# The front of the first layer by halves of the tiles, with the casts of the mask handed out anew

### What is the reference?

```python
h = h - h.mean(axis=-1, keepdims=True)
h = h / max(norm(h), 1e-12)
k, q = h @ w_k, h @ w_q                       # 64 -> 8
a = adj * softmax(k @ q.T / sqrt(8), axis=-1)
a = a / a.sum(axis=-1, keepdims=True)         # 2048 x 2048
result = (a + (a @ a) / 2 + ((a @ a) @ (a @ a)) / 6) @ h
x = x + result
```

### Which lines change?

`x` is laid out by partition on the host, so that a partition's rows are contiguous, and it comes in two halves of 8 tiles; the output leaves in the same layout. The first layer's means, norms and features are computed by halves. The squares are taken by ScalarE (`square`), which no longer casts tile 1 at the beginning, and which also makes `wk_rep`, `wq_rep`, `idb` and `less`. TensorE turns, replicates and subtracts by halves in the new order, and runs some filling matmuls (`fill_with_parts`). GpSimd waits for the features of both halves before it casts, and it casts tiles 14 and 15 in place of 9 and 11; ScalarE casts 9 and 11 instead, and casts its last tile, 13, between exponentials of the first chunk. Five small weight arrays are loaded behind the adjacency on SyncE's queue and no longer ahead of the front on ScalarE's.

```diff
-CAST = {"g": (0, 2, 5, 6, 7, 9, 11), "v": (3, 4), "a": (1, 8, 10, 12, 13, 14, 15)}
-HIDDEN = (1, 3, 4, 8, 10, 12, 13, 14, 15)
+CAST = {"g": (0, 2, 5, 6, 7, 14, 15), "v": (3, 4), "a": (1, 8, 9, 10, 11, 12, 13)}
+HIDDEN = (1, 3, 4, 8, 9, 10, 11, 12, 13)
 MASKS = [(c, j) for c in range(NC) for j in range(T) if j not in HIDDEN]
-AFTER = [(c, j) for c in range(2, NC) for j in HIDDEN if c == NC - 1 or j >= T - 4]
+AFTER = [(c, j) for c in range(2, NC) for j in HIDDEN if c == NC - 1 or j >= T - 6]
 HALF = N // 2
+ROUNDS = [(0, 0), (1, 0), (0, 1), (1, 1)]
...
+        ur = rounded[0][:, :].bitcast(F32).rearrange("p (t f) -> p t f", t=T)
+        sq_2 = rounded[1][:, :].bitcast(F32).rearrange("p (t f) -> p t f", t=T)
...
-            sp.dma_start(xs[:, :, :], x.rearrange("(t p) f -> p t f", p=P)).then_inc(S["x_in"], 16)
+            sp.dma_start(xs[:, 0:HT, :], x[:, 0:HT, :]).then_inc(S["x_in"], 16)
+            sp.dma_start(xs[:, HT:T, :], x[:, HT:T, :]).then_inc(S["x_late"], 16)
             for j in range(T):
                 sp.dma_start(adj_stage[:, j, :], adj_t[j * P:(j + 1) * P, :]).then_inc(adj_in[j], 16)
+            for dst, src in ((w2_sb[0:D, 0:D], w2), (w2t_sb[:, :], w2_t), (a2_sb[:, :], a2),
+                             (w3_sb[0:D, :, :], w3.rearrange("(s k) f -> k s f", s=2)),
+                             (bias_sb[:, :], bias3.partition_broadcast(P))):
+                sp.dma_start(dst, src).then_inc(S["w_late"], 16)
             for q in range(NC):
                 sp.wait_ge(S["y_ready"], 2 * q + 2)
-                sp.dma_start(out.rearrange("(t p) f -> p t f", p=P)[:, q * TC:q * TC + TC, :],
+                sp.dma_start(out[:, q * TC:q * TC + TC, :],
                              xs[:, q * TC:q * TC + TC, :]).then_inc(S["out_done"], 16)
             sp.wait_ge(S["out_done"], 16 * NC)
-        W_IN = 16 * 9
+        W_IN, W_LATE = 16 * 4, 16 * 5
...
+            pool.wait_ge(S["feat_ready"], 1)
             for j in CAST["g"]:
                 pool.wait_ge(adj_in[j], 16)
                 nc.gpsimd.tensor_copy(mask8[:, j, :], adj_stage[:, j, :], saturate=False)\
...
+            for dst, src in ((idf[:, :], ident), (sel_sb[:, :], sel), (wkq[:, 0, :], w_k), (wkq[:, 1, :], w_q)):
                 act.dma_start(dst, src).then_inc(S["w_in"], 16)
+            nc.scalar.preload_act_table_set("sqrt_and_others")
+            def square(dst, src, h, ready):
+                act.wait_ge(S[ready], h + 1)
+                a = slice(h * HT, (h + 1) * HT)
+                nc.scalar.activation(dst[:, a, :], src[:, a, :], ACT.Square).then_inc(S["sq_ready"], 1)
+            def k_rounding(m, h):
+                if m == 0:
+                    act.wait_ge(S["rep_ready"], 2 * h + 1)
+                else:
+                    act.wait_ge(S["k_less"], 1 + ROUNDS.index((m - 1, h)))
+                dst = k_part if m == 2 else rounded[0]
+                nc.scalar.copy(dst[0:KP, h * HALF:(h + 1) * HALF].rearrange("p (b c) -> p b c", b=2),
+                               ps[0:KP, 2 * h:2 * h + 2, :]).then_inc(S["kpart_ready" if m == 2 else "k_rounded"], 1)
+            square(sq, xc, 0, "xc_ready")
+            square(sq, xc, 1, "xc_ready")
+            square(sq_2, ur, 0, "uc_ready")
+            square(sq_2, ur, 1, "uc_ready")
+            root("first_var", 1, st[:, 3, 0:HT], st[:, 2, 0:HT], "first_std")
+            act.wait_ge(S["w_in"], W_IN)
+            act.wait_ge(S["const_set"], 11)
+            nc.scalar.copy(wk_rep[0:D, :, :], wkq[:, 0:1, :].to_broadcast([D, 9, EMB]))
+            nc.scalar.copy(wq_rep[0:D, :, :], wkq[:, 1:2, :].to_broadcast([D, 9, EMB])).then_inc(S["wa_set"], 1)
+            transposed(0, (0, 1))
+            nc.scalar.copy(idb[:, :], idf[:, :])
+            for n in range(4):
+                last = nc.scalar.activation(less[0:KP, n, :], idf[0:KP, 0:KP], ACT.Copy, scale=sel_sb[0:KP, n:n + 1])
+            last.then_inc(S["less_set"], 1)
+            root("var_ready", 1, st[:, 3, HT:T], st[:, 2, HT:T], "std_ready")
+            k_rounding(0, 0)
+            transposed(0, (2, 3))
+            k_rounding(1, 0)
+            k_rounding(0, 1)
+            k_rounding(2, 0)
+            k_rounding(1, 1)
+            k_rounding(2, 1)
             nc.scalar.preload_act_table_set("exp_and_others")
-            for j in CAST["a"][1:]:
+            for j in CAST["a"][:-1]:
                 cast(j)
             act.wait_ge(S["mrow_ready"], 1)
             nc.scalar.copy(k_part[MROW:KM, 0:CH], ps[MROW:KM, 7, :]).then_inc(S["mrow_set"], 1)
             for j in range(T):
+                if j == 6:
+                    cast(CAST["a"][-1])
                 if j in CAST["g"]:
                     act.wait_ge(S["cast_g"], CAST["g"].index(j) + 1)
...
-            fill(8)
-            for steps, n in ((3, 4), (5, 4), (8, 4), (10, 4), (11, 3), (12, 3)):
+            fill(6)
+            for steps, n in ((2, 3), (4, 4), (6, 4), (9, 4), (12, 3)):
                 pe.wait_ge(S["step"], steps)
             pe.wait_ge(S["w_in"], W_IN)
+            pe.wait_ge(S["first_feat"], 1)
+            turn_features(0)
+            pe.wait_ge(S["wa_set"], 1)
+            replicate(0, 0)
+            replicate(1, 0)
             pe.wait_ge(S["feat_ready"], 1)
-            for g in range(NC):
...
-                    last.then_inc(S["rep_ready"], 1)
+            turn_features(1)
             pe.wait_ge(S["less_set"], 1)
-            for m in range(2):
...
-            pe.wait_ge(S["part_ready"], 4)
+            subtract(0, 0, 0)
+            replicate(0, 1)
+            subtract(1, 0, 0)
+            replicate(1, 1)
+            subtract(0, 1, 0)
+            subtract(0, 0, 1)
+            subtract(1, 1, 0)
+            subtract(1, 0, 1)
+            subtract(0, 1, 1)
+            subtract(1, 1, 1)
+            def fill_with_parts(bank, n):
+                for k in range(n):
+                    nc.tensor.matmul(ps[:, bank, :], rounded[0][0:KP, 0:P], rounded[0][0:KP, 0:CH], start=True, stop=True)
+            pe.wait_ge(S["kpart_ready"], 1)
+            fill_with_parts(0, 6)
+            pe.wait_ge(S["kpart_ready"], 2)
+            pe.wait_ge(S["part_ready"], 2)
...
                     group_max(m)
                 n = m - 8 - AHEAD
                 if n < 0:
+                    fill_with_parts(6, 1)
                     continue
...
+            def without_mean(dst, src, h, ready):
+                a = slice(h * HT, (h + 1) * HT)
+                step(dve.tensor_reduce(st[:, 0, a], src[:, a, :], X, ALU.add))
+                step(dve.tensor_scalar(st[:, 1, a], st[:, 0, a], -1.0 / D, None, ALU.mult))
+                dve.tensor_tensor(dst[:, a, :], src[:, a, :], over_features(st[:, 1, a], HT), ALU.add)\
+                    .then_inc(S[ready], 1)
+            def clipped(h):
+                a = slice(h * HT, (h + 1) * HT)
+                v.wait_ge(S["xc_ready"], h + 1)
+                step(dve.tensor_scalar(ur[:, a, :], xc[:, a, :], 0.0, None, ALU.max))
+                without_mean(ur, ur, h, "uc_ready")
+            def first_spread(h):
+                a = slice(h * HT, (h + 1) * HT)
+                v.wait_ge(S["sq_ready"], h + 1)
+                step(dve.tensor_reduce(st[:, 0, a], sq[:, a, :], X, ALU.add))
+                step(dve.tensor_scalar(st[:, 2, a], st[:, 0, a], 1.0 / D, LN_EPS, ALU.mult, ALU.add))
+                step(dve.reciprocal(st[:, 4, a], st[:, 2, a]))
+            def second_spread(h):
+                a = slice(h * HT, (h + 1) * HT)
+                v.wait_ge(S["sq_ready"], 3 + h)
+                step(dve.tensor_reduce(st[:, 0, a], sq_2[:, a, :], X, ALU.add))
+                step(dve.tensor_tensor(st[:, 0, a], st[:, 0, a], st[:, 4, a], ALU.mult))
+                step(dve.tensor_scalar(st[:, 0, a], st[:, 0, a], EPS0 * EPS0, None, ALU.max))
+                step(dve.reciprocal(st[:, 1, a], st[:, 0, a]))
+                dve.tensor_tensor(st[:, 2, a], st[:, 1, a], st[:, 4, a], ALU.mult)\
+                    .then_inc(S["var_ready" if h else "first_var"], 1)
+            def features_0(h):
+                a = slice(h * HT, (h + 1) * HT)
+                v.wait_ge(S["std_ready" if h else "first_std"], 1)
+                v.wait_ge(S["uc_ready"], h + 1)
+                dve.tensor_tensor(h_feat[:, a, :], ur[:, a, :], over_features(st[:, 3, a], HT), ALU.mult)\
+                    .then_inc(S["feat_ready" if h else "first_feat"], 1)
+            def q_rounding(m, h):
+                if m == 0:
+                    v.wait_ge(S["rep_ready"], 2 * h + 2)
+                else:
+                    v.wait_ge(S["q_less"], 1 + ROUNDS.index((m - 1, h)))
+                dst = q_part if m == 2 else rounded[1]
+                dve.tensor_copy(dst[0:KP, h * HALF:(h + 1) * HALF].rearrange("p (b c) -> p b c", b=2),
+                                ps[0:KP, 4 + 2 * h:6 + 2 * h, :])\
+                    .then_inc(S["part_ready" if m == 2 else "q_rounded"], 1)
             v.wait_ge(S["x_in"], 16)
-            centre(xs[:, :, :])
```

(77 more changed lines are left out.)

### What does the profiler show before the change?

How to read it: one execution, slowest core, us unless ns; L and a number is a source line. 1 busy time by engine, 2 the same in 40 slices (tenths; PEclk the granted TensorE clock), 3 DMA queues, 4 the chain that set the end, 5 groups by cost and what they waited for, 6 DMA issues and landing times.

```text
span 537.5 us, 6092 instructions
## 1 busy us (share of the span) xinstructions
PE 450.5 (84%) x2309; PEld 210.2 (39%) x2314; DVE 376.9 (70%) x572; ACT 274.5 (51%) x317; POOL 160.8 (30%) x106
## 2 busy tenths in 40 slices
PE   4875879999999999833988898786687499999997
PEld 1321222233333334512555656564254312221597
DVE  5869895531101006677999999998999998678575
ACT  1367675623333111467677787725777284655310
POOL 7450555500000001236789888840000000000000
PEclk8598899999999999986899999999969899999999
DMA  8994000000000000000000000000000000000001
GB/s 286 403 423 190 1 0 1 0 1 0 1 0 1 0 1 0 1 1 0 1 1 0 1 1 1 0 1 1 1 0 1 0 0 1 2 0 2 0 1 40
DMA packets 7483, 18.37 MB, mean 34 GB/s; under 512 B 5280, under 2 KB 5408, under 8 KB 5408
## 3 DMA queue, kind: packets, MB, share of 16 engines
q1 hardware_dynamic: 6480, 17.83, 8.5%
q10 hardware_dynamic: 976, 0.17, 0.2%
HBM read 17.47 MB, written 0.52 MB: 33 GB/s over the span
## 4 chain that ended last, share of the span: by engine, by line
PE 48%; DVE 38%; ACT 5%; issue 4%; POOL 4%; DMA 1%; ACTq 0%; DVEq 0%; POOLq 0%
PE ps L624 21%; DVE big L1308 7%; PE ps L859 4%; PE ps L732 4%; DVE rowmax L1035 3%; DVE big L1144 3%; PE ps L920 3%; DVE ps L1338 3%; PE ps L594 2%; DVE big L1171 2%; PE ps L863 2%; PE ps L721 2%; DVE big L1152 2%; PE ps L850 2%; DVE big L1158 2%
## 5 line engine op out<-in xcount | busy, mean ns | idle before, releaser
L624 PE MATMUL ps<-big,ht 128*64 128x512 f32 x384 | 84.3, 594 | 0.0
L721 PE MATMUL ps<-big 128*128 128x512 f32 (+3 forms) x92 | 38.3, 531 | 24.7 <-DVE big L1158 24.6
L732 PE MATMUL ps<-big,feat 128*66 128x128 f32 (+3 forms) x368 | 58.1, 314 | 0.0
L1054 DVE TENSOR_TENSOR ht<-ps,st 128x512 f32<-128x512 f32 x6 | 4.2, 692 | 69.6 <-PE ps L637 69.6
L256 POOL TENSOR_TENSOR big<-big 128x1024 f32<-128x1024 f32 x16 | 43.1, 2693 | 29.9 <-ACT big L379 29.9
L471 ACT ACTIVATE big<-ps,st 128x1024 f32<-128x1024 f32 x32 | 35.7, 1115 | 29.2 <-PE ps L850 29.0
L732 PEld LDWEIGHTS ps<-big,feat 128*66 128x66 f32 x368 | 43.3, 138 | 17.7 <-issue 14.0
L624 PEld LDWEIGHTS ps<-big,ht 128*64 128x64 f32 x384 | 26.9, 137 | 51.3 <-issue 51.3
L1338 DVE SCALAR_TENSOR_TENSOR ps<-big,st 128x1024 f32<-128x1024 f32 x32 | 41.3, 1293 | 7.8 <-ACT big L471 7.0
L1035 DVE TENSOR_REDUCE rowmax<-ps 128x1 f32<-128x1024 f32 x32 | 37.8, 1220 | 10.0 <-PE ps L584 9.0
L317 ACT ACTIVATE big<-ps 128x512 f32 (+1 forms) x64 | 35.1, 595 | 16.3 <-PE ps L594 9.3
(11 more groups left out here) (239 smaller groups left out, 802.4 us busy)
## 6 DMA issues: line engine op xcount, KB each, us to landing
big<-in_adj_t SPq DMA_DIRECT2D x16, 1024.0 KB, 21.4
xs<-in_x SPq DMA_DIRECT2D x1, 512.0 KB, 4.6
out<-xs SPq DMA_DIRECT2D x4, 128.0 KB, 2.0
idf<-in_ident ACTq DMA_DIRECT2D x1, 64.0 KB, 3.2
w_sb<-in_w ACTq DMA_DIRECT2D x1, 32.0 KB, 11.1
bias_sb<-in_bias ACTq DMA_DIRECT2D x1, 32.0 KB, 13.3
sel_sb<-in_sel ACTq DMA_DIRECT2D x1, 2.0 KB, 4.1
wkq<-in_w_k ACTq DMA_DIRECT2D x1, 2.0 KB, 3.8
```

The costliest lines, as they stand in the source:

```text
L624: last = nc.tensor.matmul(ps[h * D:(h + 1) * D, 6 + n % 2, :], src, attn[:, j, c * CH:(c + 1) * CH], start=(j == 0), stop=(j == T - 1))
L721: last = nc.tensor.matmul(gram_bank(c)[:, s * P:(s + k) * P], xa[:, j * P:(j + 1) * P], xt[:, i * P:(i + k) * P], start=True, stop=True)
L732: return nc.tensor.matmul(ps[0:AUG, bank, (i % TC) * P:(i % TC + k) * P], src, w, start=first, stop=True, skip_group_check=True)
```

### What were the times without the change?

| what | us |
|---|---|
| median of 3 runs (lowest to highest) | 538.93 (536.45 to 540.36) |
| profiled execution: its own time, its span | 539.33, 537.5 |
| busy in the span: PE, VectorE, ScalarE, GpSimd | 450.5, 376.9, 274.5, 160.8 |
| 0 to 21 us: PE, VectorE, ScalarE, GpSimd busy | 12.70, 14.87, 4.69, 11.75 |
| 21 to 40 us: the same | 15.05, 12.23, 11.03, 11.41 |
| 40 to 53 us: the same | 7.38, 11.89, 9.54, 0.00 |
| 100 to 115 us: the same | 14.84, 4.37, 8.14, 7.11 |

### Faster or slower?

New time over old: 0.9939, so faster.

| | before | after |
|---|---|---|
| median of 20 executions, us | 539.37 (536.07 to 543.76) | 536.68 (534.01 to 539.08) |
| span of the profiled execution, us | 537.5 | 534.5 |
| row maxima begin | 40.94 | 36.09 |
| first propagation of TensorE begins | 81.87 | 78.93 |

The ratio of the times is 0.9939, with a 95% interval of 0.9915 to 0.9962, so the change is faster: by 2.7 us between the medians, by about 3.3 us by the ratio (2.0 to 4.6 by its interval). In the two traces the row maxima begin 4.85 us earlier, but the propagation only 2.94 us, and the span ends 3.0 us earlier.

The account below looks back on a forecast made before the run. A serial chain to 38.49 us, then VectorE's maxima and ScalarE's exponentials until about 81, then a full TensorE. -5.0 (front) + 1.2 (cast) - 0.3 (output) was about -4.1 us; forecast 534.6 us, range 531 to 538.5.

Parts of the forecast that it names:

- -5.0 us in the front: Front before the row maxima: halved x, squares on ScalarE and interleaved halves start the maxima 5 us earlier, nearly all kept.
- +1.2 for a cast between exponentials: First chunk's exponentials: ScalarE's 1.91 us cast of tile 13 now stands inside them, charged 1.2 us.
- -0.3 at the output: Output store: longer pieces bring perhaps 0.3 us.
- as many as before: Score stage: the number of masks and exponentials is unchanged; no time term was given for it.
- The row maxima were forecast at about 36 us: End of the front: with fillings and far constant, row maxima start 5 us earlier, at about 36 us.
- the features were forecast at 14.5 and 19.5 us: Inside the front: first half's features ready at about 14.5 us, second's at 19.5, instead of both at 21.5.
- the last part of `q` at 33.5: End of the rounding rounds, the two halves interleaved: last q part at about 33.5 us instead of 38.5.

### Why the number came out right, and which steps did not

The forecast was 534.6 us, from -5.0 us in the front, +1.2 for a cast between exponentials and -0.3 at the output. That sum is -4.1 and gives 534.8 from 538.93; the other 0.2 us have no term. It came out at 536.68, 2.7 us below the kernel before, inside the range of 531 to 538.5 and on the side that was forecast. The cause is another than the one forecast, so the near number is luck.

**The main cause is the new hand-out of casts and masks (GpSimd casts and masks tiles 14 and 15 in place of 9 and 11), not the new front.** With that hand-out alone put into the kernel before, the kernel took 536.35 us, a ratio of 0.9942 (0.9909 to 0.9975), where the whole change has 0.9939 (0.9915 to 0.9962); with it alone taken out of the kernel after, 538.91 us and 0.9985 (0.9959 to 1.001). The mechanism is in the trace. Between two chunks VectorE splits its row maxima in parts with four small operations that TensorE and then ScalarE wait for. While GpSimd masks tiles 5, 6, 7, 9 and 11 without a pause, two of the four last 0.86 and 1.01 us instead of 0.17; with 14 and 15 in place of 9 and 11, GpSimd has paused after tile 7, and none does. From the first cast into the parts to the next row maximum that is 0.70 in place of 2.23 us behind the second chunk, and 0.70 in place of 2.19 behind the third: 3.0 us, of which 2.9 arrive at ScalarE's next operand row. In two executions whose fronts ended alike, TensorE's first propagation began 3.26 us earlier with the hand-out. The same hand-out has a price, too: in three of the seven traces that have it GpSimd's cast of tile 14 met a small operation behind the first chunk, which cost 1.6 us there. And one trace does not fit: with the hand-out taken out of the kernel after, the slow small operations were back, but the propagation began at 78.34 us and not later than 78.93, at a higher clock and without that collision; its longer span arose behind the first layer (324.5 us instead of 322.7). So that the hand-out carries the gain is shown by the times; that all of it comes by the small operations is argued from the traces of the old front.

The prediction said that masks and exponentials were "as many as before", which is true, and left it there; it counted work and did not ask what the work stood beside. This is the step that failed, and it hid a term of -3.0 us, with the 1.6 us for tile 14's cast against it.

**The front's 5 us.** The row maxima were forecast at about 36 us and began at 36.09, from 40.94. But the unchanged kernel, traced a second time, began them at 37.08 with the same work: its clock was full from 15 to 35 us, where the first trace had 0.72, and its far constant took 0.19 us, where the first trace had 1.26 beside a cast of GpSimd. These are some 2.2 and 1.1 us of the 3.9 between the two. By these two traces about 1 us of the 4.85 belongs to the new front (with the hand-out alone, the old front even ended at 36.20 us in one trace and 37.52 in another), and what comes of it at the end is too small to be measured (0.9985, with an interval that holds 1, for the new front without the hand-out). The step that failed was to read one execution's low clock and its collision as the kernel's length. GpSimd's wait for the features, put alone into the kernel before, brought the maxima to 35.82 us and no gain in the time (0.999, 0.9956 to 1.0023). Inside the front, the features were forecast at 14.5 and 19.5 us and came at 17.67 and 22.33, the last part of `q` at 33.5 and came at 34.66. Two small operations of VectorE stood behind GpSimd's memsets (1.79 and 0.92 us, 2.4 us lost), as `x` now came early enough to meet them, and the second half waited 2.53 us for a root that ScalarE took only behind its copies. The far constant gave 1.06 us back, as GpSimd had no tile to cast just then. These misses cancelled, so the forecast start of 36 us was luck as well.

**What is given back.** From the start of the maxima to the propagation it took 42.84 us after and 40.93 before, 1.9 us more, where the prediction charged 1.2 for a cast of ScalarE that now stands between exponentials. The terms, by the first traces of the two kernels: the first chunk's maxima 9.74 for 9.23 (+0.5, at half clock with filling matmuls between); tile 14's cast against a small operation (+1.55, not foreseen); the second chunk's maxima, with tile 13's cast in them, 14.15 for 11.58 (+2.6); the third chunk's 10.97 for 10.65 (+0.3); the two boundaries -3.0. The cast was sized at 1.2 us and costs about 1.4 by estimate, from two kernels of like clock with and without a cast in that place (13.44 and 12.03 us for the same maxima), which differ in the hand-out too. The other 1.2 of the 2.6 us stand beside a clock of 0.50 from 50 to 55 us, where before had 0.86; that the clock is their cause is not shown. Whether moving that cast away pays in the time is open: with it ahead of the exponentials the propagation began 4.2 us earlier, and the ratio stayed 0.9939.

**The output.** The output's longer pieces were to bring 0.3 us; the store's landing went from 2.0 to 1.8 us.

**What is not settled.** With TensorE made to wait for the features of both halves, the maxima of the new design began 3.45 us later, some 1.7 of it by a turning at half clock, and the time was 538.04 against 536.68 us with overlapping intervals. The layout of `x`, the squares on ScalarE and the late arrays were not tried alone; all of the new front together, without the hand-out, came to 0.15%, with an interval that holds zero. What decides in which stretch TensorE's clock is low was not tried either.

### What carries over to other kernels?

Before moving work between VectorE and GpSimd, list the small VectorE operations on the chain that several engines wait for, and see what GpSimd does at that moment: which tiles GpSimd takes, and when, was worth as much here as the whole change with its rewritten front. Take a second trace of the unchanged kernel before explaining its front; two of them differed by 3.9 us in the start of a stage and by 0.6 us in the span; and the layers behind the changed one took 322.7 to 324.6 us in eleven traces, which is as much as many a small change is worth. And put a change's small parts into the old kernel one by one: here the three lines of the hand-out carried the gain of the whole change.

### What was not expected of the hardware?

A small VectorE operation can be held until the GpSimd instruction beside it ends: 4.53 + 1.79 = 6.32 us beside a memset that ends at 6.29; 46.05 + 1.73 = 47.78 beside a cast that ends at 47.75. The row maxima (TENSOR_REDUCE from PSUM) keep their 1.13 to 1.23 us beside the same casts, and a reduction from SBUF took 0.68 us at 6.96 beside a memset that ran from 6.76 to 8.56. Nor is every small operation held: in the kernel with GpSimd's wait a copy of 64x72 at 19.95 us took 0.22 us inside a cast that began at 19.38. The Trainium skill, "SBUF — State Buffer", section "Who interferes with whom", says that VectorE and GpSimd share a port pair as an exclusive lock held for a whole instruction, taken by VectorE's copies, casts and tensor_scalar in their two-port modes and by tensor_tensor with both inputs in SBUF against a GpSimd instruction that reads SBUF, and never by tensor_reduce on this chip. The rows of the held operations and of the reductions agree with it; whether that copy could enter such a mode no run here shows.

TensorE's granted clock fell to its lower level, 1.2 GHz, in different places of one and the same kernel: from 10 to 25 us in one execution of the unchanged kernel, and from 40 to 55 us in the other. What the second gained in the front it lost behind it: 3.9 us at the start of the maxima, 2.1 at the propagation, 0.9 at the last addition of the first layer, and at the end of the span nothing, which came 0.6 us later. In the kernel with GpSimd's wait (0.50 from 35 to 55 us) the 5.1 us of the front were 0.9 at the propagation. In the kernel after with tile 13 cast ahead of the exponentials the clock was 0.96 or more from 25 to 50 us, and there the early start was kept as far as the propagation. Why is open; nothing was tried that would tell it apart. The Trainium skill, "TensorE: Matmul & The Clock Gate", section "Part 1: The HAM clock gate (the "warmup" mystery)", says that the point at which the clock changes varies between executions of one kernel, as it does in the two traces of the kernel before.
